# Attention values of a key step with 256 query columns, computed beside those of the next step

## The chip, the core and the metric

The kernel runs on one core of one Trainium2 chip. The metric is the device time of one execution in microseconds; the time of a kernel is the median of several executions. A profiled execution has a span (first to last instruction) and a time a little above it.

## What is computed

One transformer block over x of 4 x 1024 tokens of 128 values: a modulated layer norm, causal attention with 16 heads of 8 dimensions and rotary positions, a gated residual, a second modulated layer norm, and a mixture of 8 experts with the best two of each token. The part that matters here, cut from the reference:

```python
scores = jnp.einsum('bnqh,bnkh->bnqk', q, k) / scale
causal = jnp.tril(jnp.ones((l, l), bool))
scores = jnp.where(causal, scores, jnp.finfo(scores.dtype).min)
attn = jax.nn.softmax(scores, axis=-1)
ctx = jnp.einsum('bnqk,bnkh->bnqh', attn, v)
```

## The kernel before

It is written with explicit semaphores; each engine runs its instructions in the order of the code. Three parts follow each other: norms and projections, the attention, and the router with the experts. Only the attention is touched by the change.

**Units.** The attention goes through 16 units (`UNITS`) of four heads (`G`). A unit has 12 key steps (`KEYS`, `NQ`), each of 128 keys. Steps 0 to 3 belong to query chunk 0 (512 columns), steps 4 to 11 to chunk 1. On the diagonal only the query columns from the key block on are computed: steps 0 to 3 have 512, 384, 256 and 128 columns, steps 4 to 7 have 512, and steps 8 to 11 again 512, 384, 256 and 128.

**One step.** `score` (L1055 is its matmul) computes k times q for four heads on TensorE. A step of 512 or 384 columns has four items of one head each, a narrower one two items of two heads. Two items are computed at a time, at j = 0 and j = 2, into a ring of three PSUM banks (`SCORE_RING`); before the pair the semaphore `score_banks_free` says that enough banks are empty. ScalarE's `exp` (L589) turns each item into `probs`, which has three buffers, step q in buffer q modulo 3 (`BUFS`). On the diagonal GpSimd's `mask_diagonals` (L451) then zeroes what lies above it. `weigh_values` (L1033) multiplies `probs` by the values of the unit, four heads side by side, and adds into one bank (`B_CTX`); its last matmul raises `probs_given_back`. The first Exp of step q waits for that count to reach step q - 3: the buffer was read. After steps 3 and 11 ScalarE copies the context out (L597), and TensorE turns it (L1018).

**Between them.** TensorE also computes, a unit ahead, the scores' row maxima in pieces (`max_piece`, L997, with masks at L1003) into two pairs of banks; VectorE reduces each piece (L776) and so empties the pair. The negated maxima are turned (`turn_neg`, L1011), copied by VectorE (L797) and brought by DMA into two rows of q. `FILLS`, a table planned from the widths, says in which slot which of these is issued.

**The order of TensorE's loop.** Loop step g has four slots j. In slot j it issues, if there is one, the pair of scores of step g, in slot 1 (`VALUES_SLOT`) the values of step g - 2, and then what `FILLS` has for the slot. So the scores run two steps ahead of the values. Loop step g runs on across units: at g = 12 of a unit the scores are those of step 0 of the next one, and the values those of step 10.

**Names.** S(q,0) and S(q,2) are the two pairs of scores of step q, E(q,0) to E(q,3) its Exps, V(q) its values; "the loop step" is the one whose scores are issued.

Of the kernel before, what the change touches and what calls it, by code (L numbers as in the profile page):

```python
# [26 lines left out]
P = 128  # L27
# [3 lines left out]
CH = 512  # L31
# [24 lines left out]
def key_steps():  # L56

    out = []
    for c in range(2):
        for kb in range(CB * (c + 1)):  # L60
            out.append((c, kb, max(0, kb - CB * c) * P))
    return out


KEYS = key_steps()
NQ = len(KEYS)
# [13 lines left out]
NI = len(ITEMS)  # L80
SLOTS = G * NQ
VALUES_SLOT = 1
CTX_AT = [CB * G + 2, SLOTS + 2]


# [23 lines left out]
def vector_banks():  # L109
# [9 lines left out]
    def fill(slot, kind, unit, which):  # L119
        place[kind, unit, which] = len(place)  # L120
        fills.setdefault(slot, []).append((kind, unit, which))
# [16 lines left out]
    for s in range(SLOTS * UNITS):  # L138
# [7 lines left out]
        for c in range(2):  # L146
            if s >= CTX_AT[c] and (s - CTX_AT[c]) % SLOTS == 0:
                fill(s, CTX, (s - CTX_AT[c]) // SLOTS, c)
    fill(SLOTS * UNITS, CTX, UNITS - 1, 1)
# [7 lines left out]
def build(nc, x, w_in5, cols_in, wo, wgT, w1T, w3T, w2T, cT, wmod,  # L157
# [6 lines left out]
    with ExitStack() as ctx:  # L164
# [32 lines left out]
        def region(*tenants):  # L197

            out, sizes = {}, []
            for t in tenants:  # L200
                stack = ExitStack()
                sizes.append((sum(int(np.prod(s[1:])) * (2 if d == BF16 else 4) for _, s, d in t), t))
                for name, shape, dt in t:
                    out[name] = sb(name, shape, dt, stack)
                stack.close()
            most = max(s for s, _ in sizes)
            sb(f"region_{len(regions)}", [P, most // 4])
            regions.append(most)
            return out
# [485 lines left out]
        def _(dve):  # L695
# [70 lines left out]
            def reduce_piece(v, m):  # L766

                banks, qb, _, w, part = PIECES[m]
                at = PLACE[PIECE, v, m]
                dve.wait_ge(S["filled"], at + 1)  # L770
                n = len(banks[0])
                dst = neg[:, part, banks[0][0]::G // 2 if n == 1 else 1, qb % CB].rearrange("p (b j) -> p b j", j=n)
                src = ps[:, bank_of(at):bank_of(at) + 2, 0:n * w].rearrange("p b (j w) -> p b j w", j=n)
                if n == 1:
                    dst, src = dst[:, :, 0], src[:, :, 0]
                nc.vector.tensor_reduce(dst, src, axis=X, op=ALU.max, negate=True).then_inc(S["emptied"], 1)  # L776
# [150 lines left out]
        def _(pe):  # L927
# [93 lines left out]
            def weigh_values(u, q):  # L1021

                c, kb, off = KEYS[q]
                if q in DIAGONAL:
                    pe.wait_ge(S["mask_done"], len(DIAGONAL) * u + (DIAGONAL.index(q) + 1))
                else:
                    pe.wait_ge(S["score_banks_free"], NI * u + FIRST_ITEM[q + 1])
                if kb == 0:
                    pe.wait_ge(S["v_staged"], u + 1)
                    if u or c:  # L1030
                        pe.wait_ge(S["ctx_evac"], 2 * u + c)
                for h in range(G):
                    last = mm(ps[32 * h:32 * h + 32, B_CTX, off:], v_unit[:, u % BUFS, kb, h, :],  # L1033
                              probs[:, q % BUFS, h, off:], start=kb == 0, stop=kb == CB * (c + 1) - 1)
                    if q == NQ - 1 and h == G - 2:
                        last.then_inc(S["units_done"], 1)
                last.then_inc(S["probs_given_back"], 1)

            def score(u, q, j):

                c, kb, off = KEYS[q]
                k, w, n = u % BUFS, CH - off, FIRST_ITEM[q] + j
                if j % 2 or n >= FIRST_ITEM[q + 1]:
                    return
                if kb == j == 0:
                    pe.wait_ge(neg_loaded[c], 16 * NEG_DMAS * (u + 1))
                at = NI * u + n
                if at + 1 >= SCORE_RING:
                    pe.wait_ge(S["score_banks_free"], at + 2 - SCORE_RING)
                heads = len(ITEMS[n][1])  # L1050
                for i in range(heads):
                    for bank in range(2):
                        h = ITEMS[n + bank][1][i]
                        rows = slice(PAIR * (h // 2), PAIR * (h // 2 + 1))
                        last = mm(ps[:, (at + bank) % SCORE_RING, i * w:(i + 1) * w],  # L1055
                                  k_s[k][rows, h % 2, kb * P:(kb + 1) * P],
                                  q_s[k][rows, c * CH + off:(c + 1) * CH], start=True, stop=True)
                        if i == heads - 1:
                            last.then_inc(S["scores_ready"], 1)

            def fill_banks(slot):
                for kind, u, which in FILLS.get(slot, ()):
                    if kind == PIECE:
                        max_piece(u, which)
                    elif kind == NEG:
                        turn_neg(u, which)
                    else:
                        turn_context(u, which)
# [6 lines left out]
            for g in range(NQ * UNITS + 2):  # L1075
                for j in range(G):
                    if g < NQ * UNITS:
                        score(*divmod(g, NQ), j)
                    if g >= 2:
                        if j == VALUES_SLOT:  # L1080
                            weigh_values(*divmod(g - 2, NQ))
                        fill_banks(G * (g - 2) + j)
            fill_banks(SLOTS * UNITS)

# [160 lines left out]
```

## Time and profile before

| | us |
|---|---|
| median of 3 runs | 932.12 |
| lowest and highest | 930.16, 932.43 |
| the profiled execution's own time | 930.15 |
| its span | 928.4 |
| TensorE busy (matmuls) | 796.5, 86% of the span |
| VectorE busy | 677.3, 73% |
| ScalarE busy | 559.4, 60% |
| GpSimd busy | 369.4, 40% |

The busy shares are means over three parts with different limits. The attention runs from about 90 to 577 us. In the timelines a row is one instruction or several alike in succession (x4); a matmul on 32-bit data can be two instructions, so four matmuls of values stand as x8. Matmuls are pipelined, so that a row can start before the one above it has ended. "PEld" is the loading of weights, beside the matmuls.

### The profile page before, as it was taken

How to read it: one execution, taken by the hardware profiler on the slowest of the kernel's cores; microseconds unless marked ns; L12 is line 12 of the kernel's file. 1: busy time of each engine (PE TensorE's matmuls, PEld its weight loads, DVE VectorE, ACT ScalarE, POOL GpSimd, SP SyncE). 2: the span in 40 equal slices, each digit the busy share in tenths (PEclk: the TensorE clock that was granted, in tenths of full speed). 3: DMA queues.
4: the chain of work that ended last, by engine and by line, in shares of the span. 5: the costliest groups of instructions: out<-in, count | busy, mean ns of one | idle time of the engine just before them, and what ended most of it. 6: DMA issues, size and time to landing. Idle time of an engine off the chain costs nothing.

```text
span 928.4 us, 15177 instructions
## 1 busy us (share of the span) xinstructions
PE 796.5 (86%) x5440; PEld 468.1 (50%) x5440; DVE 677.3 (73%) x1020; ACT 559.4 (60%) x1075; POOL 369.4 (40%) x366
## 2 busy tenths in 40 slices
PE   5987889888888888888888887647999999999997
PEld 4543333333333333333333332636877877877875
DVE  5897678878787787778777750585777777777775
ACT  4921666676676667666766677844555555555553
POOL 6860122112211221112111211665666667667664
PEclk9985899999999999999999999856999999999998
DMA  6595311011101110111011000003131221221310
GB/s 209 187 291 177 135 38 35 4 38 38 37 3 37 38 37 3 37 39 37 6 33 38 2 2 1 1 3 109 62 70 47 83 72 48 80 72 52 79 35 11
DMA packets 33113, 53.98 MB, mean 58 GB/s; under 512 B 4768, under 2 KB 14496, under 8 KB 32544
## 3 DMA queue, kind: packets, MB, share of 16 engines
q1 hardware_dynamic: 31312, 50.48, 19.1%
q10 hardware_dynamic: 1744, 2.73, 0.8%
q8 instruction: 36, 0.59, 0.3%
q14 instruction: 21, 0.17, 0.1%
HBM read 37.34 MB, written 15.34 MB: 57 GB/s over the span
## 4 chain that ended last, share of the span: by engine, by line
PE 44%; POOL 20%; issue 13%; DVE 12%; ACT 9%; DMA 1%; POOLq 0%; ACTq 0%; DVEq 0%; SPq 0%
POOL gw_f L501 18%; PE ps L1033 15%; PE ps L1055 12%; PE ps L997 9%; DVE neg L776 8%; ACT probs L589 6%; PE ps L1003 2%; PE ps L1018 2%; PE ps L960 1%; PE ps L961 1%; ACT k L555 1%; ACT g_hi L672 1%; PE ps L954 1%; POOL rstd L294 1%; DVE g_f L887 1%
## 5 line engine op out<-in xcount | busy, mean ns | idle before, releaser
L776 DVE TENSOR_REDUCE neg<-ps 128x2 f32<-128x1024 f32 (+2 forms) x320 | 351.6, 1117 | 98.5 <-PE ps L1003 60.6
L589 ACT ACTIVATE probs<-ps 128x512 f32<-128x512 f32 (+2 forms) x640 | 320.5, 555 | 153.7 <-PE ps L1055 148.4
L451 POOL TENSOR_SCALAR_AFFINE_SELECT probs<-probs 128x512 f32<-128x512 f32 x128 | 81.6, 637 | 416.3 <-ACT probs L589 416.3
L501 POOL TENSOR_TENSOR gw_f<-g_f,wb 128x512 f32<-128x512 f32 x128 | 187.3, 1478 | 99.2 <-DVE g_f L887 99.1
L1055 PE MATMUL ps<-q,k 64*128 64x512 f32 (+3 forms) x768 | 150.4, 416 | 46.0 <-ACT probs L589 45.7
L997 PE MATMUL ps<-k,q 64*128 64x512 f32 (+2 forms) x640 | 146.0, 453 | 28.9 <-DVE neg L776 28.0
L1033 PE MATMUL ps<-probs,v_unit 128*32 128x512 f32 (+3 forms) x1536 | 168.1, 511 | 0.4 <-POOL probs L451 0.2
L892 DVE TENSOR_TENSOR g_lo<-gw_f,g_hi 128x512 fp32r<-128x512 f32 x128 | 115.6, 904 | 53.8 <-ACT g_hi L672 53.6
L1055 PEld LDWEIGHTS ps<-q,k 64*128 64x128 f32 x768 | 68.7, 189 | 129.2 <-ACT probs L589 122.1
L672 ACT ACTIVATE g_hi<-gw_f 128x512 fp32r<-128x512 f32 x128 | 80.7, 632 | 74.0 <-POOL gw_f L501 67.1
L997 PEld LDWEIGHTS ps<-k,q 64*128 64x128 f32 x640 | 63.0, 193 | 109.3 <-DVE neg L776 56.4
L668 ACT ACTIVATE s_f<-ps 128x512 f32<-128x512 f32 x128 | 75.8, 593 | 60.3 <-PE ps L1155 60.3
L887 DVE TENSOR_TENSOR g_f<-ps,s_f 128x512 f32<-128x512 f32 x128 | 87.5, 684 | 23.3 <-ACT s_f L668 22.1
L1153 PE MATMUL ps<-h_hi,w_hi 128*128 (+1 forms) x256 | 101.3, 396 | 2.1 <-DVE g_f L887 1.0
L1154 PE MATMUL ps<-h_lo,w_hi 128*128 (+1 forms) x256 | 101.1, 395 | 0.0
L1155 PE MATMUL ps<-h_hi,w_lo 128*128 (+1 forms) x256 | 101.1, 395 | 0.0
L1003 PE MATMUL ps<-maskb,identb 64*128 64x128 bf16 (+2 forms) x768 | 57.2, 229 | 0.0
L1153 PEld LDWEIGHTS ps<-h_hi,w_hi 128*128 128x128 f32 x256 | 48.9, 191 | 12.8 <-DVE g_f L887 1.5
L1164 PE MATMUL ps<-g_hi,w_hi 128*128 128x512 f32 x128 | 51.1, 399 | 4.0 <-DVE g_lo L892 4.0
L1155 PEld LDWEIGHTS ps<-h_hi,w_lo 128*128 128x128 f32 x256 | 48.9, 191 | 10.4
L1154 PEld LDWEIGHTS ps<-h_lo,w_hi 128*128 128x128 f32 x256 | 48.9, 191 | 10.4
L1033 PEld LDWEIGHTS ps<-probs,v_unit 128*32 128x32 f32 x1536 | 30.6, 108 | 41.0 <-issue 27.5
(115 smaller groups left out, 748.1 us busy)
## 6 DMA issues: line engine op xcount, KB each, us to landing
wb<-expert_w SPq DMA_DIRECT2D x64, 256.0 KB, 3.3
q<-q_split SPq DMA_DIRECT2D x64, 104.0 KB
k<-k_split SPq DMA_DIRECT2D x64, 96.0 KB
q_split<-qk_hi SPq DMA_DIRECT2D x16, 256.0 KB, 3.8
k_split<-qk_hi SPq DMA_DIRECT2D x16, 256.0 KB, 3.8
x_sb<-in_x SPq DMA_DIRECT2D x4, 512.0 KB, 4.3
q_split<-qk_lo SPq DMA_DIRECT2D x8, 256.0 KB, 3.7
k_split<-qk_lo SPq DMA_DIRECT2D x8, 256.0 KB, 3.8
```

Source lines behind the costliest of these rows:

```text
L501: nc.gpsimd.tensor_tensor(gw_f[:, f % AHEAD, :], g_f[:, f % AHEAD, :], wb[:, f // 2, :], ALU.mult).then_inc(S["gw_done"], 1)
L589: nc.scalar.activation(probs[:, q % BUFS, heads[0]:heads[-1] + 1, off:], ps[:, at % SCORE_RING, 0:len(heads) * (CH - off)].rearrange("p (h ...
L672: nc.scalar.activation(g_hi[:, f % AHEAD, :], gw_f[:, f % AHEAD, :], ACT.Copy).then_inc(S["ghi_done"], 1)
L776: nc.vector.tensor_reduce(dst, src, axis=X, op=ALU.max, negate=True).then_inc(S["emptied"], 1)
L887: nc.vector.tensor_tensor(g_f[:, f % AHEAD, :], ps[:, 2 * (f % 2) + 1, :], s_f[:, f % AHEAD, :], ALU.mult).then_inc(S["g_done"], 1)
L892: nc.vector.tensor_tensor(g_lo[:, f % AHEAD, :], gw_f[:, f % AHEAD, :], g_hi[:, f % AHEAD, :].bitcast(F32), ALU.subtract).then_inc(S["glo_ ...
L997: last = mm(ps[:, bank + n, 0:heads * w], q_s[k][rows(n), qb * P:(qb + 1) * P], k_s[k][rows(n), first:first + heads, c0:c0 + w], start=Tru ...
L1033: last = mm(ps[32 * h:32 * h + 32, B_CTX, off:], v_unit[:, u % BUFS, kb, h, :], probs[:, q % BUFS, h, off:], start=kb == 0, stop=kb == CB ...
L1055: last = mm(ps[:, (at + bank) % SCORE_RING, i * w:(i + 1) * w], k_s[k][rows, h % 2, kb * P:(kb + 1) * P], q_s[k][rows, c * CH + off:(c + 1 ...
L1153: mm(bank, hi[:, fs], h2_hi[:, tok], start=True, stop=False)
L1154: mm(bank, hi[:, fs], h2_lo[:, tok], start=False, stop=False)
L1155: last = mm(bank, lo[:, fs], h2_hi[:, tok], start=False, stop=True)
```

## The change

The values of a step with 256 query columns (steps 2 and 10) are no longer issued in slot 1 of their own loop step. They are issued one loop step later, in slot 1, directly ahead of the values of the step with 128 columns (3 and 11). All other steps keep their place. The waits inside `weigh_values` and `exp` are as they were.

```diff
 VALUES_SLOT = 1
+VALUES_OF = {q: () if CH - KEYS[q][2] == 2 * P else (q - 1, q) if CH - KEYS[q][2] == P else (q,) for q in range(NQ)}
...
                         if j == VALUES_SLOT:
-                            weigh_values(*divmod(g - 2, NQ))
+                            u, q = divmod(g - 2, NQ)
+                            for of in VALUES_OF[q]:
+                                weigh_values(u, of)
```

TensorE's rows in loop steps 4 and 5 of the second unit, before. The scores of step 4 stand first; `32x256` is V(2), `32x128` V(3). A line is a group of equal matmuls; numbers behind q and k tell the buffer.

```order
L1055 MATMUL ps<-q1,k1 128x512 x2
L1033 MATMUL ps<-probs,v_unit 32x256 x4
L997 MATMUL ps<-k2,q2 128x512 x2
L1055 MATMUL ps<-q1,k1 128x512 x2
L1011 MATMUL ps<-identf,neg_split 32x128
L997 MATMUL ps<-k2,q2 128x512 x2
L1003 MATMUL ps<-maskb,identb 128x2x128 x2
L1003 MATMUL ps<-maskb,identb 128x2x64 x2
L1055 MATMUL ps<-q1,k1 128x512 x2
L1033 MATMUL ps<-probs,v_unit 32x128 x4
L1055 MATMUL ps<-q1,k1 128x512 x2
```

The same place after (line numbers are one higher):

```order
L1056 MATMUL ps<-q1,k1 128x512 x2
L998 MATMUL ps<-k2,q2 128x512 x2
L1056 MATMUL ps<-q1,k1 128x512 x2
L1012 MATMUL ps<-identf,neg_split 32x128
L998 MATMUL ps<-k2,q2 128x512 x2
L1004 MATMUL ps<-maskb,identb 128x2x128 x2
L1004 MATMUL ps<-maskb,identb 128x2x64 x2
L1056 MATMUL ps<-q1,k1 128x512 x2
L1034 MATMUL ps<-probs,v_unit 32x256 x4
L1034 MATMUL ps<-probs,v_unit 32x128 x4
L1056 MATMUL ps<-q1,k1 128x512 x2
```

V(2) has moved behind the pair S(5,0), ahead of V(3); the pieces and the turned maxima (L1011) of step 4 have moved up by one place.

TensorE's rows in loop steps 12 and 13 of the second unit, before, that is, steps 0 and 1 of the next unit's scores (`q2,k2`); `32x256` is V(10), `32x128` V(11):

```order
L1055 MATMUL ps<-q2,k2 128x512 x2
L1033 MATMUL ps<-probs,v_unit 32x256 x4
L997 MATMUL ps<-k0,q0 128x384 x2
L1003 MATMUL ps<-maskb,identb 128x128 x2
L1003 MATMUL ps<-maskb,identb 128x64 x2
L1055 MATMUL ps<-q2,k2 128x512 x2
L1011 MATMUL ps<-identf,neg_split 32x128
L997 MATMUL ps<-k0,q0 128x384 x2
L1003 MATMUL ps<-maskb,identb 128x128 x2
L1003 MATMUL ps<-maskb,identb 128x64 x2
L1055 MATMUL ps<-q2,k2 128x384 x2
L1033 MATMUL ps<-probs,v_unit 32x128 x4
```

After:

```order
L1056 MATMUL ps<-q2,k2 128x512 x2
L998 MATMUL ps<-k0,q0 128x384 x2
L1004 MATMUL ps<-maskb,identb 128x128 x2
L1004 MATMUL ps<-maskb,identb 128x64 x2
L1056 MATMUL ps<-q2,k2 128x512 x2
L1012 MATMUL ps<-identf,neg_split 32x128
L998 MATMUL ps<-k0,q0 128x384 x2
L1004 MATMUL ps<-maskb,identb 128x128 x2
L1004 MATMUL ps<-maskb,identb 128x64 x2
L1056 MATMUL ps<-q2,k2 128x384 x2
L1034 MATMUL ps<-probs,v_unit 32x256 x4
L1034 MATMUL ps<-probs,v_unit 32x128 x4
```

V(10) has moved out of step 0 and stands behind S(1,0), ahead of V(11).

## Rows read from the trace of the kernel before

**Rows 1.** The page, TensorE's busy line and its granted clock in 40 slices of the span.

```profile
PE 796.5 (86%) x5440; PEld 468.1 (50%) x5440; DVE 677.3 (73%) x1020; ACT 559.4 (60%) x1075; POOL 369.4 (40%) x366
...
PEclk9985899999999999999999999856999999999998
```

**Rows 2.** Busy time by stretch: length, each engine's busy us (instructions), then TensorE's granted clock.

```profile
305.11:335.40 30.29, 26.34 (x246) 11.32 (x250) 24.34 (x32) 20.78 (x43) 6.69 (x10) 1.00 0.12 29
365.68:397.35 31.67, 27.75 (x246) 11.61 (x250) 24.38 (x32) 20.79 (x42) 5.44 (x9) 0.95 0.12 28
379.70:383.10 3.40, 3.08 (x14) 0.77 (x14) 2.36 (x2) 2.24 (x5) 0.00 (x0) 0.50 0.01 2
```

**Rows 3.** Waits between 305.11 and 335.40: waiter <- waited for: total us, times, longest.

```profile
ACT probs L589 <- PE ps L1055: 10.5, 15, 1.4
...
PE ps L1055 <- ACT probs L589: 2.5, 6, 0.6
```

**Rows 4.** Timeline, TensorE, steps 4 and 5: start us, us, instruction, [idle before <- releaser].

```profile
313.56 0.50 PE L997 MATMUL ps<-k,q 64*128 64x512 f32 x2
...
314.22 0.64 PE L1033 MATMUL ps<-probs,v_unit 128*32 128x256 f32 x8
314.79 0.50 PE L997 MATMUL ps<-k,q 64*128 64x512 f32 x2
315.12 0.40 PE L1055 MATMUL ps<-q,k 64*128 64x512 f32 x2
...
316.61 0.50 PE L997 MATMUL ps<-k,q 64*128 64x512 f32 x2 [0.88 <-DVE neg L776]
...
317.10 0.48 PE L1055 MATMUL ps<-q,k 64*128 64x512 f32 x2
317.51 0.43 PE L1033 MATMUL ps<-probs,v_unit 128*32 128x128 f32 x8
318.27 0.50 PE L1055 MATMUL ps<-q,k 64*128 64x512 f32 x2 [0.33 <-ACT probs L589]
```

**Rows 5.** Timeline, ScalarE, steps 4, 5 and 7 of the same unit.

```profile
314.32 2.32 ACT L589 ACTIVATE probs<-ps 128x512 f32<-128x512 f32 x4 [0.79 <-PE ps L1055]
317.62 1.79 ACT L589 ACTIVATE probs<-ps 128x512 f32<-128x512 f32 x3 [0.97 <-PE ps L1055]
...
321.64 1.09 ACT L589 ACTIVATE probs<-ps 128x512 f32<-128x512 f32 x2 [0.28 <-PE ps L1055]
```

**Rows 6.** Timeline, VectorE, step 4 of the same unit.

```profile
314.10 2.46 DVE L776 TENSOR_REDUCE neg<-ps 128x2 f32<-128x1024 f32 x2 [0.57 <-PE ps L997]
```

**Rows 7.** Timeline, the last context copy, TensorE and ScalarE.

```profile
576.48 0.42 PE L1033 MATMUL ps<-probs,v_unit 128*32 128x128 f32 x8 [0.24 <-POOL probs L451]
577.00 0.60 ACT L597 ACTIVATE cat<-ps 128x512 f32<-128x512 f32 x1 [1.28 <-PE ps L1033]
```

**Rows 8.** Timeline, VectorE, steps 0 and 1 of the next unit.

```profile
335.12 2.29 DVE L776 TENSOR_REDUCE neg<-ps 128x4 f32<-128x1024 f32 x2 [0.51 <-PE ps L1003]
...
338.04 0.96 DVE L776 TENSOR_REDUCE neg<-ps 128x2 f32<-128x768 f32 x1 [0.46 <-PE ps L1003]
```

**Rows 9.** Timeline, TensorE, steps 0 and 1 of the next unit.

```profile
337.46 0.44 PE L997 MATMUL ps<-k,q 64*128 64x384 f32 x2 [0.53 <-DVE neg L776]
...
337.84 0.42 PE L1055 MATMUL ps<-q,k 64*128 64x384 f32 x2
338.19 0.42 PE L1033 MATMUL ps<-probs,v_unit 128*32 128x128 f32 x8
338.55 0.50 PE L997 MATMUL ps<-k,q 64*128 64x512 f32 x2
...
338.98 0.42 PE L1055 MATMUL ps<-q,k 64*128 64x384 f32 x2
```

**Rows 10.** Timeline, ScalarE, step 1 of the next unit.

```profile
338.29 0.87 ACT L589 ACTIVATE probs<-ps 128x384 f32<-128x384 f32 x2 [0.46 <-PE ps L1055]
339.44 0.49 ACT L589 ACTIVATE probs<-ps 128x384 f32<-128x384 f32 x1 [0.28 <-PE ps L1055]
```

## The prediction

> **What bounds the kernel now.** First the page: in the attention slices TensorE is busy to eight or nine tenths and TensorE's clock is nearly always the full one; over the span it is 86% busy [rows 1]. That alone would say that TensorE sets the pace and that one edge less between groups of matmuls is pure gain. The next view, the busy time by stretch, speaks against it. One unit of four heads takes 30.29 us (from one unit's first Exp to the next's), and in it TensorE is busy 26.34, VectorE 24.34 and ScalarE 20.78 us [rows 2]: nobody is full. The waits of that unit show why: ScalarE waits 10.5 us in 15 pieces for scores, and other rows of that view have TensorE wait in turn [rows 3]. The pace is set by round trips: scores fill two of three banks, ScalarE's Exp empties one, the next scores start. I call step q's score pairs S(q,0) and S(q,2), its Exps E(q,0) to E(q,3), its values V(q). In the timeline around step 5, S(5,0) starts at 317.10 and ends at 317.58, E(5,0) starts at 317.62, 0.04 later, takes 0.60 (one follows another after 0.49, as the 1.09 of two shows), and S(5,2) starts at 318.27, 0.05 after its end, having waited 0.33 [rows 4, 5]. From there on each row of the unit follows from the one before it.
>
> So a change here has to be read from who waits for V. Exp of step q writes a buffer of `probs` that V(q-3) read: there are three. Before, V(2) stands in loop step 4, one whole step before E(5,0) needs its buffer, and V(10) stands one step before E(1,0) of the next unit needs it. After, both stand in the very step that needs them.
>
> **The change part by part.** Nothing is added or taken away: the same matmuls, weight loads, Exps, masks and DMAs. Sixteen units move V(2), and sixteen move V(10); the last V(10) has no next unit behind it. On SP and POOL nothing is moved past anything. The masks of steps 2 and 10 are needed later than before, so they cannot become a wait.
>
> *What is taken out of loop step 4.* V(2) goes from 314.22, where it held TensorE 0.57 us up to the next row's start. The piece behind it and S(4,2) move ahead. S(4,2) needs E(4,0) emptied: 314.32 + 0.60 + 0.05 = 314.97, against 315.12, so it gains 0.15. The next piece, at 316.61, waited 0.88 for VectorE [rows 4], whose two reductions run from 314.10 to 316.56 without a stop and were started by a piece ahead of V(2) [rows 6]. That piece therefore stays at 316.61, and S(5,0) at 317.10. Gain: nothing; the cover that swallows it is VectorE's pair of reductions.
>
> *What is put into loop step 5.* V(2) starts where V(3) started, at 317.51. It takes 0.64 [rows 4] and ends at 318.15. What ScalarE needs to react to the end of such a block is seen where the last context copy waits: the block from 576.48 ends at 576.90, the copy starts at 577.00, so 0.10 [rows 7]; after scores it is 0.04. I take 0.09: E(5,0) starts at 318.24 in place of 317.62, **0.62 late**. V(3), behind V(2), ends by 317.51 + 0.57 + 0.43 = 318.51, before S(5,2) can start (318.24 + 0.60 + 0.05 = 318.89), so it is not on the path. Queued behind the wait on ScalarE are E(5,1) to E(5,3) and the context copy, and on TensorE S(5,2) and the piece behind it, for which VectorE waits. All are 0.62 late. I followed the unit from there to its end and found no wait for anything that is not itself late by as much; the delay is kept. The bounds: 0.57 with 0.04 in place of 0.09, and below that only if the block's own end is modelled late: a join might save the 0.15 of edge that I work out below, which gives 0.42 at the least.
>
> *Loop step 12, the next unit's step 0.* V(10) leaves the place ahead of a piece that feeds VectorE: two reductions take 2.29 from 335.12, of 1.23 (half of 2.46) and 0.96, so 0.10 of it is waiting for the piece [rows 6, 8]. With V(10) gone this **gains 0.10** for the piece at 337.46 and S(1,0) at 337.84 [rows 9].
>
> *Loop step 13.* V(10) starts 0.35 behind S(1,0) (338.19 against 337.84), takes 0.64 like V(2) [rows 4], and 0.09 on E(1,0) starts: 1.08 behind S(1,0), where it was 338.29 - 337.84 = 0.45. S(1,2) needs it emptied: 1.08 + 0.49 + 0.05 = 1.62. TensorE's own queue reaches S(1,2) after 0.35 + 0.57 (V(10), as V(2)) + 0.36 (V(11), to the row at 338.55) + 0.43 (the piece, to 338.98) = 1.71. Before it was 338.98 - 337.84 = 1.14 [rows 9, 10]. So S(1,2) is 0.48 (if the queue is shorter than its rows) to 0.57 late; I take **0.52**, and 0.42 with the gain of 0.10.
>
> *The edge saved.* A block of 256 columns takes 0.57 to the next row's start, one of 128 takes 0.36 [rows 4, 9]: 0.21 for 128 columns, so 0.15 of each is edge. Joining two saves at most that, and only where TensorE's queue is the limit; that is the 0.48 of the last paragraph. At step 5 it is worth nothing. The Trainium skill (TensorEngine Tiling (Array Packing), Key Properties) says that a change of tiling mode drains TensorE, which speaks for joining the blocks; the trace agrees that an edge costs something.
>
> The sum: 16 x 0.62 + 15 x 0.42 = 9.9 + 6.3 = 16.2 us. The profiled execution took 930.15 us (span 928.4): 946.4. The median of the three is 932.12, so 948.3 by it. Between the two I say 947.
>
> **The rivals.**
> 1. *The edge decides.* If ScalarE could bear the later E(5,0) and E(1,0), and TensorE's queue were the limit, each pair would save 0.15: 32 x 0.15 = 4.8, giving 925 to 927. For it speaks the 86% of the page. Against it: S(5,2) waited 0.33 for ScalarE with nothing else queued ahead of it, so a later Exp is a later S(5,2) at once. It would decide only if ScalarE had an Exp in hand longer than the 0.62; at 317.62 it had been idle 0.97 [rows 5]. This is the case that ends faster.
> 2. *Partly absorbed.* Some wait later in the unit that I read as bound to TensorE is bound to something that is not late, and swallows one of the two delays. Then it is 16 x 0.62 or 15 x 0.42 alone: 936.5 to 940 on the profiled execution, 938.5 to 942 by the median. For it: VectorE has waits in nearly every step, so its chain might have room. Against it: those are VectorE waiting, not being waited for.
> 3. *The clock falls more often.* Three times within the sixteen units the granted clock is half for 3.4 us (one of them stands in the rows); such a unit, from 365.68, takes 31.67 and not 30.29 [rows 2, 10]: 1.4 us each. In rows, the half-clock stretch begins at 379.70, after step 4's waits of TensorE. The change opens a longer wait at that very place and another at step 13. If every unit had one, it would be 13 x 1.4 = 18 more: 965; one or two more give 948.5 to 951. The Trainium skill (TensorE: Matmul & The Clock Gate, HAM oscillation) warns that idle gaps let the clock drop and that it is then paid repeatedly. It would speak for this rival; the trace agrees that a unit with such a stretch is longer by 1.4 us.
> 4. *Waits hidden anyway.* V(2) moved within a step that has room: no change, 930 to 933. Against it are the same rows as against rival 1.
>
> **How the numbers follow.** Forecast 0.74; rival 1 0.04; rival 2 0.11; rival 3 with a clock loss in most units 0.07; rival 4 0.04. The forecast's own bounds are 16 x 0.42 + 15 x 0.38 = 12.4 below (942.6 on the profiled execution) and 16 x 0.63 + 15 x 0.47 = 17.1 above (949.2 by the median), with one or two half-clock stretches more, 952. The range goes down to 940 to take in the nearer part of rival 2: 940 to 952. What a measurement of this kernel can tell from no change is about 0.3%, 2.8 us. Faster 0.04, within it 0.04, slower 0.92, from the same cases.
>
> **What would show it.** In the changed kernel's trace: ScalarE's Exps of step 5 wait for the values, not for scores, and start about 1.1 us behind S(5,0) and not 0.52; the same at step 1, 1.08 and not 0.45; the stretch in step 4 with no values does not end sooner, and TensorE's wait for VectorE there grows from 0.88 to about 1.3; a unit without a half-clock stretch takes 31.3 us in place of 30.29. The forecast is wrong if a unit comes out under 30.8 us, if the joined blocks take clearly less than 0.57 + 0.43, or if the count of half-clock stretches leaves two to five.

## The result, and the profile after

| | before | after |
|---|---|---|
| median, us (8 runs each) | 932.46 | 955.46 |
| lowest and highest, us | 930.16, 934.55 | 952.58, 960.83 |
| span of the profiled execution, us | 928.4 | 959.6 |
| TensorE's granted clock, mean of the span | 0.945 | 0.921 |

The ratio of the times is 1.0255, with a 95% interval of 1.0226 to 1.0285: 2.5% slower. 947 was forecast, in a range of 940 to 952. The sign and the first mechanism were right. The size was not: the median lies 3.5 us above the range, and the step that missed is the one on the clock (below). The profiled execution of the changed kernel took 961.36 us, the longest of its ten, and that of the kernel before 930.15, about its lowest, so the two traces lie 31.2 us apart where the medians lie 23.0. A second comparison, on another chip, gave 1.0242 (1.0157 to 1.0327), below as e11_after_again.

The busy line and the clock line of the changed kernel's page stand beside [rows 1]. TensorE's share has hardly moved, but the clock line now has an 8 in one slice out of three or four of the attention:

```profile
PE 815.2 (85%) x5440; PEld 479.1 (50%) x5440; DVE 674.0 (70%) x1020; ACT 559.6 (58%) x1075; POOL 368.8 (38%) x366
...
PEclk9985789989998998999899997875999999999998
```

The busy time by stretch beside [rows 2]: a unit at full clock, a unit with a half-clock stretch in it, and such a stretch itself, at a granted clock of 0.50, that is 1.2 GHz of 2.4. (Length, then each engine's busy time with its instructions in brackets, then the granted clock.)

```profile
384.07:415.25 31.18, 26.24 (x246) 11.53 (x246) 24.15 (x32) 20.77 (x43) 5.42 (x9) 1.00 0.11 28
350.59:384.07 33.48, 28.96 (x246) 12.36 (x245) 24.19 (x32) 20.78 (x42) 5.42 (x9) 0.90 0.11 27
363.50:370.32 6.82, 6.24 (x38) 2.13 (x32) 3.24 (x3) 3.78 (x8) 0.00 (x0) 0.50 0.02 5
```

A clean unit takes 31.18 us in place of 30.29, at the same busy times: 0.89 of pure waiting. A unit with a half-clock stretch takes 33.48; the stretch is 6.8 us long, where it was 3.4, and it costs 2.3 us in place of 1.4.

The waits of the clean unit, beside [rows 3]:

```profile
ACT probs L590 <- PE ps L1056: 8.5, 11, 1.4
...
PE ps L1056 <- ACT probs L590: 3.6, 8, 0.6
...
ACT probs L590 <- PE ps L1034: 2.7, 2, 1.6
```

The last row is new. Twice in the unit ScalarE waits for L1034, the values, 2.7 us together, and only 11 of its waits are for scores (8.5 us), where 15 were (10.5 us).

TensorE around step 5, beside [rows 4]:

```profile
394.26 0.51 PE L1056 MATMUL ps<-q,k 64*128 64x512 f32 x2 [0.45 <-ACT probs L590]
394.69 0.28 PE L1012 MATMUL ps<-identf,neg_split 128*32 128x128 f32 x1
395.80 0.50 PE L998 MATMUL ps<-k,q 64*128 64x512 f32 x2 [0.82 <-DVE neg L777]
...
396.29 0.48 PE L1056 MATMUL ps<-q,k 64*128 64x512 f32 x2
396.70 0.86 PE L1034 MATMUL ps<-probs,v_unit 128*32 128x256 f32 x16
398.11 0.50 PE L1056 MATMUL ps<-q,k 64*128 64x512 f32 x2 [0.56 <-ACT probs L590]
```

ScalarE there, beside [rows 5], and VectorE, beside [rows 6]:

```profile
393.61 2.27 ACT L590 ACTIVATE probs<-ps 128x512 f32<-128x512 f32 x4 [0.79 <-PE ps L1056]
397.46 1.78 ACT L590 ACTIVATE probs<-ps 128x512 f32<-128x512 f32 x3 [1.59 <-PE ps L1034]
```

```profile
393.38 2.36 DVE L777 TENSOR_REDUCE neg<-ps 128x2 f32<-128x1024 f32 x2 [0.56 <-PE ps L998]
```

S(5,0) starts at 396.29. The joined values (x16, with V(2) in front) follow at 396.70 and E(5,0) starts at 397.46, 1.17 behind S(5,0); before it was 0.52. Its idle time has grown from 0.97 to 1.59 and is ended by L1034. S(5,2) then starts 1.82 behind S(5,0), and 1.17 before. TensorE still waits 0.82 for VectorE in step 4 at 395.80: the 0.57 us of V(2) that left step 4 bought almost nothing. Where they went is the 0.45 that S(4,2), at 394.26, now waits for ScalarE. The two reductions of VectorE last 2.36 in place of 2.46, as the second no longer waits for its piece.

Steps 0 and 1, TensorE beside [rows 9] and ScalarE beside [rows 10]:

```profile
385.94 0.44 PE L998 MATMUL ps<-k,q 64*128 64x384 f32 x2 [0.50 <-DVE neg L777]
...
386.32 0.41 PE L1056 MATMUL ps<-q,k 64*128 64x384 f32 x2
386.67 0.86 PE L1034 MATMUL ps<-probs,v_unit 128*32 128x256 f32 x16
387.46 0.50 PE L998 MATMUL ps<-k,q 64*128 64x512 f32 x2
...
387.98 0.44 PE L1056 MATMUL ps<-q,k 64*128 64x384 f32 x2
```

```profile
384.07 2.27 ACT L590 ACTIVATE probs<-ps 128x512 f32<-128x512 f32 x4 [1.37 <-PE ps L1056]
387.44 1.51 ACT L590 ACTIVATE probs<-ps 128x384 f32<-128x384 f32 x3 [1.09 <-PE ps L1034]
```

S(1,0) at 386.32, E(1,0) at 387.44: 1.12 later, and 0.45 before. S(1,2) comes at 387.98, 1.66 behind S(1,0) in place of 1.14.

### The profile page after: what moved, and what is told of

Same layout as the page of the kernel before. It is cut to its first block, busy times and chain, and to the rows that moved or that the text cites. A ratio compares the mean times of both kernels' runs of the same rounds, so it can differ in the third digit from the quotient of the medians.

```text
span 959.6 us, 15177 instructions
## 1 busy us (share of the span) xinstructions
PE 815.2 (85%) x5440; PEld 479.1 (50%) x5440; DVE 674.0 (70%) x1020; ACT 559.6 (58%) x1075; POOL 368.8 (38%) x366
## 4 chain that ended last, share of the span: by engine, by line
PE 44%; POOL 19%; issue 14%; DVE 11%; ACT 9%; DMA 2%; POOLq 0%; ACTq 0%; DVEq 0%; SPq 0%
POOL gw_f L502 17%; PE ps L1034 16%; PE ps L1056 12%; PE ps L998 8%; DVE neg L777 8%; ACT probs L590 6%; PE ps L1004 2%; PE ps L1019 2%; DMA x_sb<-in_x 1%; PE ps L961 1%; PE ps L962 1%; DVE stats L283 1%; ACT k L556 1%; ACT g_hi L673 1%; PE ps L955 1%
## 5 line engine op out<-in xcount | busy, mean ns | idle before, releaser
L1056 PE MATMUL ps<-q,k 64*128 64x512 f32 (+3 forms) x768 | 159.0, 438 | 60.5 <-ACT probs L590 60.5
L1034 PE MATMUL ps<-probs,v_unit 128*32 128x512 f32 (+3 forms) x1536 | 170.8, 535 | 0.2 <-POOL probs L452 0.2
L1056 PEld LDWEIGHTS ps<-q,k 64*128 64x128 f32 x768 | 71.0, 195 | 161.1 <-ACT probs L590 147.3
L998 PEld LDWEIGHTS ps<-k,q 64*128 64x128 f32 x640 | 65.6, 201 | 97.0 <-DVE neg L777 55.4
L888 DVE TENSOR_TENSOR g_f<-ps,s_f 128x512 f32<-128x512 f32 x128 | 87.5, 684 | 23.3 <-ACT s_f L669 22.1
L1034 PEld LDWEIGHTS ps<-probs,v_unit 128*32 128x32 f32 x1536 | 35.2, 113 | 39.8 <-issue 20.4
L1158 PEld LDWEIGHTS ps<-h_hi,w_lo 128*128 128x128 f32 x256 | 48.9, 191 | 10.5
```

The lines of the kernel that those rows point to most:

```text
L888: nc.vector.tensor_tensor(g_f[:, f % AHEAD, :], ps[:, 2 * (f % 2) + 1, :], s_f[:, f % AHEAD, :], ALU.mult).then_inc(S["g_done"], 1)
L998: last = mm(ps[:, bank + n, 0:heads * w], q_s[k][rows(n), qb * P:(qb + 1) * P], k_s[k][rows(n), first:first + heads, c0:c0 + w], start=Tru ...
L1158: last = mm(bank, lo[:, fs], h2_hi[:, tok], start=False, stop=True)
```

## The experiments

The theories: **A**, a unit is longer because E(5,0) and E(1,0) wait for the values that give their buffer back; **B**, its rival, the values cost by where they stand in TensorE's queue; **C**, the rest of the loss is half-clock stretches, brought by TensorE's idle time in step 4; **D**, its rival, those are chance.

All experiments are read by the length of a unit at full clock, taken from one unit's first Exp to the next's, and by how many of the units 1 to 14 hold a half-clock stretch. The stretches are those of one profiled execution of each kernel. The time alone would mislead, as the part behind the attention is not equally long in each execution. On the chips of the first four and of the last three runs the kernel before spread from 929.7 to 947.8 us and from 929.5 to 948.0, with a mean granted clock from 0.946 down to 0.928; those executions left no trace, so where they lost it is not shown.

| kernel | unit at full clock | units 1 to 14 with a stretch | times |
|---|---|---|---|
| before | 30.27 to 30.29 | 3 | 932.46 |
| after | 31.16 to 31.19 | 6 | 955.46 |
| e1_after_4bufs | 30.43 to 30.47 | 2 | 938.38, beside 934.88 |
| e2_after_fill | 31.14 to 31.19 | 0 | 950.79, beside 934.88 |
| e3_before_fill | 30.28 to 30.29 | 1 | 940.51, beside 934.88 |
| e4_only_step2 | 30.82 to 30.85 | 0 | 943.54, beside 934.88 |
| e5_only_step10 | 30.60 to 30.64 | 1 | 943.31 in one run, beside 930.48 |
| e6_end_of_step | 29.97 to 29.99 | 0 | 920.79, beside 930.48 |
| e7_after_fill_step4 | 31.14 to 31.20 | 0 | 958.57 in one run, beside 930.48 |
| e8_after_fill_step0 | 31.14 to 31.19 | 6 | 966.15 in one run, beside 930.48 |
| e9_joined_early | 30.06 to 30.08 | 1 | 927.44, beside 934.23 |
| e10_before_4bufs | 30.27 to 30.29 | 4 | 934.48 in one run, beside 934.23 |
| e11_after_again | 31.15 to 31.20 | 5 | 954.11, beside 934.23 |

(Unit 14, the last in front of the final one, has fewer pieces; its 29.2 to 30.4 us are left out of the first column.)

### The wait taken away: four buffers

```diff
+PBUFS = 4
...
-            [("probs", [P, BUFS, G, CH], F32)
+            [("probs", [P, PBUFS, G, CH], F32)
...
-                if n == FIRST_ITEM[q] and NQ * u + q >= BUFS:
-                    act.wait_ge(S["probs_given_back"], NQ * u + q + 1 - BUFS)
+                if n == FIRST_ITEM[q] and NQ * u + q >= PBUFS:
+                    act.wait_ge(S["probs_given_back"], NQ * u + q + 1 - PBUFS)
```

The other places of `probs` take step q modulo 4 likewise, and `cat` and `bias_rows` move into a part of SBUF that is free during the attention; ScalarE waits for one DMA more ahead of the attention. Its control is the same edit in the order before.

> The changed order with four buffers of `probs` in place of three, so that the Exp of step q waits for V(q-4); two small tensors are moved in SBUF to make room. Theory A (the late Exp costs: the joined values release the buffer that E(5,0) and E(1,0) wait for): E(5,0) starts again within 0.1 us of the end of S(5,0), a unit at full clock takes 30.0 to 30.3 us in place of 31.17, and the half-clock stretches fall back to about three of 3.4 us: 926 to 934 us. Rival B (the pair of value blocks costs where it stands, by being longer in TensorE's queue, and step 4 by TensorE's idle stretch): a unit stays near 31.1 us and the time at 952 to 960.

> The order before with four buffers of `probs`, made as in the first experiment: its control. Theory A: no Exp waited for its buffer before, so a unit stays at 30.27 us at full clock. Any other unit time would mean that the room made in SBUF changes something by itself, and the 30.43 to 30.47 of the changed order with four buffers would have to be read against it.

With four buffers, the changed order's unit is 30.47 us, and its control's 30.27:

```profile
338.68:369.15 30.47, 26.07 (x246) 11.49 (x246) 24.15 (x32) 20.78 (x43) 5.44 (x9) 1.00 0.12 30
```

```profile
340.18:370.45 30.27, 26.33 (x246) 11.31 (x248) 24.33 (x32) 20.77 (x42) 5.42 (x9) 1.00 0.12 30
```

Of the 0.89 us, 0.7 is the wait for the buffer. ScalarE around step 5 shows it gone, with TensorE above it (L1059 are the scores, L1037 the values, L593 the Exps here):

```profile
350.81 0.48 PE L1059 MATMUL ps<-q,k 64*128 64x512 f32 x2
351.21 0.86 PE L1037 MATMUL ps<-probs,v_unit 128*32 128x256 f32 x16
352.00 0.50 PE L1059 MATMUL ps<-q,k 64*128 64x512 f32 x2
```

```profile
351.31 1.82 ACT L593 ACTIVATE probs<-ps 128x512 f32<-128x512 f32 x3 [0.91 <-PE ps L1059]
```

E(5,0) at 351.31 is 0.50 behind S(5,0), as before the change, and waits for scores again. Theory A holds for the bulk; its unit of 30.0 to 30.3 us does not, nor does its time of 926 to 934 (938.38; behind the last Exp the profiled execution, the longest of its ten, took 359.2 us, and 352.7 before). The 0.16 to 0.20 that remain are TensorE's queue in step 1:

```profile
340.93 0.42 PE L1059 MATMUL ps<-q,k 64*128 64x384 f32 x2
341.29 0.86 PE L1037 MATMUL ps<-probs,v_unit 128*32 128x256 f32 x16
342.07 0.49 PE L1001 MATMUL ps<-k,q 64*128 64x512 f32 x2
...
342.50 0.42 PE L1059 MATMUL ps<-q,k 64*128 64x384 f32 x2
```

S(1,2) starts at 342.50, 1.57 behind S(1,0), with no wait ahead of it: the joined values and a piece are simply in its way (1.14 before). Part of it comes back in step 0, where S(1,0) is earlier. So rival B had a share too: 0.2 of the 0.9.

### One move at a time

```diff
-VALUES_OF = {q: () if CH - KEYS[q][2] == 2 * P else (q - 1, q) if CH - KEYS[q][2] == P else (q,) for q in range(NQ)}
+VALUES_OF = {q: () if q == 2 else (q - 1, q) if q == 3 else (q,) for q in range(NQ)}
```

and with 10 and 11 in place of 2 and 3.

> Only V(2) is moved next to V(3); V(10) stays in its own step. Theory A: a unit at full clock takes 30.27 + 0.54 = 30.8 us (E(5,0) late by what the changed kernel shows there), 16 units 8.6 us, so 941 us and what the half-clock stretches add or take. If the delay of step 5 were swallowed later in the unit, the unit would take 30.3.

> Only V(10) is moved next to V(11); V(2) stays. Theory A with the two delays adding: the changed kernel's unit is 0.90 longer than the one before (31.17 against 30.27) and step 2 alone gave 0.56, so this unit takes 30.27 + 0.34 = 30.6 us at full clock. If the two delays shared something, it would be 30.3 or 31.1.

```profile
341.82:372.66 30.84, 26.26 (x246) 11.43 (x250) 24.24 (x32) 20.77 (x43) 5.42 (x9) 1.00 0.12 29
```

```profile
337.19:367.79 30.60, 26.28 (x246) 11.43 (x245) 24.25 (x32) 20.78 (x42) 5.44 (x9) 1.00 0.12 29
```

Step 2 alone costs 0.56 us a unit, step 10 alone 0.33, and the sum is the 0.89 of both. The delays add, and nothing later in the unit swallows either: rival 2 of the prediction falls. The first of them shows something else. In step 4 its TensorE waits as in the changed kernel, 0.46 and 0.82 us:

```profile
351.68 0.50 PE L1056 MATMUL ps<-q,k 64*128 64x512 f32 x2 [0.46 <-ACT probs L590]
352.11 0.28 PE L1012 MATMUL ps<-identf,neg_split 128*32 128x128 f32 x1
353.21 0.51 PE L998 MATMUL ps<-k,q 64*128 64x512 f32 x2 [0.82 <-DVE neg L777]
```

None of its units 1 to 14 has a half-clock stretch all the same. So neither a longer unit nor these waits alone bring one.

### The half clock

The matmul that turns the maxima stands where TensorE then waits for VectorE, so it can be repeated there without cost. The repeats write the same values to the same place.

```diff
+                for _ in range((2, 4)[c == 0] - 1):
+                    tp(ps[0:G * 2 * CB, bank, 0:P], neg_split[:, c].rearrange("p h s q -> p (h s q)").bitcast(F32), identf[:])
                 tp(ps[0:G * 2 * CB, bank, 0:P], neg_split[:, c].rearrange("p h s q -> p (h s q)").bitcast(F32), identf[:]
                    ).then_inc(S["filled"], 1)
```

Both the changed kernel (e2_after_fill) and the one before (e3_before_fill) were given them. For step 4 alone the range is `range(3 * (c == 0))`, for step 0 alone `range(3 * (c == 1))`.

> The changed kernel, with the matmul that turns the maxima (L1012) written four times in a row in step 4 and twice in step 0; the repeats write the same values to the same place and stand where TensorE then waits for VectorE. Theory C (some 10 us of the loss are half-clock stretches, which follow TensorE's idle stretches in steps 4 and 5): the half-clock stretches of units 1 to 14 become fewer or go, a unit stays at 31.2 us, the time falls to 942 to 947. Rival D (the half clock comes from something else, or the stretches are a matter of chance): the time stays at 952 to 960, or rises by the repeats, 0.1 us each.

> The changed kernel with the repeats (four in a row) in step 4 alone. If the half-clock stretches come from TensorE's idle stretch in step 4, which ends about 2 us ahead of where they begin, they go here as with all repeats: no unit from 1 to 14 above 31.3 us. If step 0's idle stretch matters as much, about as many units as before stay at 33.5.

> The changed kernel with the repeats (four in a row) in step 0 alone. If step 4 is the cause, five to seven of the units 1 to 14 take 33.5 us, as in the changed kernel. Four repeats there may last longer than TensorE's wait (0.5 us), so a unit may be 0.1 to 0.2 us longer.

> The kernel before, with the same repeats. Theory C: the three half-clock stretches at 1.4 us each go, 4 us less: 926 to 929. Rival D: 932 or a little above.

Step 4 of a unit of e2_after_fill, on TensorE (L1013 are the repeats):

```profile
318.95 0.50 PE L1058 MATMUL ps<-q,k 64*128 64x512 f32 x2 [0.45 <-ACT probs L590]
319.38 0.50 PE L1013 MATMUL ps<-identf,neg_split 128*32 128x128 f32 x3
319.72 0.27 PE L1014 MATMUL ps<-identf,neg_split 128*32 128x128 f32 x1
320.49 0.51 PE L998 MATMUL ps<-k,q 64*128 64x512 f32 x2 [0.49 <-DVE neg L777]
```

The wait for VectorE falls from 0.82 to 0.49 and everything else stands where it stood. From unit 1's first Exp to the end of unit 14 in the changed kernel, and to 2.2 us past it with the repeats:

```profile
125.48:574.95 449.47, 382.64 (x3376) 165.74 (x3374) 337.39 (x433) 290.84 (x589) 84.38 (x133) 0.95 0.10 26
```

```profile
121.77:559.50 437.73, 373.17 (x3437) 164.42 (x3436) 337.26 (x433) 292.99 (x592) 84.83 (x133) 1.00 0.11 27
```

With all repeats, or with those of step 4 alone, the clock is full over the whole stretch; with those of step 0 alone six units have their 6.8 us at half clock:

```profile
309.34:340.49 31.15, 26.53 (x249) 11.73 (x248) 24.16 (x32) 20.78 (x42) 6.68 (x10) 1.00 0.11 29
```

```profile
350.55:384.04 33.49, 29.28 (x249) 12.60 (x249) 24.20 (x32) 20.79 (x42) 5.44 (x9) 0.90 0.11 26
```

A clean unit is as long in all of these kernels (31.14 to 31.20 us), so nothing but the stretches differs: the half-clock stretches of the changed kernel need the wait in step 4, and go when it is shortened to 0.49. To the end of unit 14 the kernel with all repeats takes 435.5 us and the changed one 449.5, 14.0 more; 6 x 2.3 = 13.8 is the price of its six stretches. The wait is needed, but it is not enough, as e4_only_step2 has it and has no stretch.

Nor are they mere chance (D). In the changed kernel they begin at 138.2, 203.1, 298.6, 363.5, 459.1 and 523.9 us, that is, 65 and 96 us apart in turn, and the same two distances come back in e8_after_fill_step0 and e11_after_again; in the kernel before and in e10_before_4bufs they are all 92.2 us apart. So the rhythm of the unit has a part in which units are hit. What sets these distances no run here shows.

The expected time did not come: 950.79 and 958.57, not 942 to 947. The part behind the last Exp took 363.5 and 369.2 us in the profiled executions, where it took 353.9 in the changed kernel's and 352.7 in the one before. There the clock was lower too, 0.91 against 0.93:

```profile
575.73:928.40 352.67, 308.47 (x1402) 251.77 (x1394) 244.57 (x404) 186.62 (x330) 224.54 (x165) 0.93 0.20 54
```

```profile
587.27:950.80 363.53, 316.51 (x1402) 258.43 (x1394) 243.64 (x404) 186.31 (x331) 224.05 (x165) 0.91 0.20 53
```

```profile
586.89:956.10 369.21, 320.60 (x1402) 261.24 (x1394) 243.71 (x404) 186.41 (x331) 224.12 (x165) 0.91 0.19 52
```

In the order before (e3_before_fill), the repeats left one stretch of the three in units 1 to 14, and gave no gain in time: 1.0068 (1.0015 to 1.0120). Its profiled execution, 946.69, was the longest of its ten, with 369.8 us behind the last Exp. Whether the repeats help there is not settled.

Why the experts' part loses its clock stays open too. It is not the chip alone: on the chip of e5 to e8 the kernel before stayed within 930.0 to 932.2, while e5_only_step10, e7 and e8 took 362.5, 369.2 and 361.6 us behind the last Exp, and e6_end_of_step 352.5. All four kernels with repeats are long there (361.6 to 369.8), but so are e1, e4 and e5 without any (359.2 to 362.5). That the repeats, or the time at which the attention ends, bring this loss is a rival that no run rules out; so the gain of the repeats is shown for the attention, not for the whole kernel.

### Later, but not too late

```diff
-                        if j == VALUES_SLOT:
+                        if j == (3 if (g - 2) % NQ in (2, 10) else VALUES_SLOT):
                             weigh_values(*divmod(g - 2, NQ))
```

> The order before, but V(2) and V(10) go from slot 1 to slot 3 of their own loop step, ahead of what the plan of bank fills has there: later in the queue, yet still one step ahead of the Exp that needs the buffer. Theory A: moving them costs nothing, as the Exps wait for scores as before, and S(4,2) and the piece of step 0 come earlier: a unit takes 30.1 us, 30.27 at most. Rival B (any move of the values out of slot 1 costs): 30.5 us or more.

This is the kernel before with V(2) and V(10) moved by two slots, not by four: behind S(4,2) and S(0,2), still in their own loop step.

```profile
332.30:362.27 29.97, 26.32 (x246) 11.28 (x245) 24.23 (x32) 20.77 (x42) 5.42 (x9) 1.00 0.13 30
```

```profile
341.95 0.50 PE L1055 MATMUL ps<-q,k 64*128 64x512 f32 x2 [0.46 <-ACT probs L589]
342.38 0.64 PE L1033 MATMUL ps<-probs,v_unit 128*32 128x256 f32 x8
...
343.49 0.51 PE L997 MATMUL ps<-k,q 64*128 64x512 f32 x2 [0.25 <-DVE neg L776]
...
343.98 0.48 PE L1055 MATMUL ps<-q,k 64*128 64x512 f32 x2
```

```profile
344.49 1.78 ACT L589 ACTIVATE probs<-ps 128x512 f32<-128x512 f32 x3 [0.92 <-PE ps L1055]
```

V(2) at 342.38 now fills the time in which TensorE would wait for VectorE (0.25 left of 0.88). E(5,0), at 344.49, is 0.51 behind S(5,0) and waits for scores. The unit takes 29.97 us, even less than expected. 920.79 us against 930.48, a ratio of 0.9910 (0.9883 to 0.9938): faster than both kernels, with no half-clock stretch in the units. Whether they are gone because the wait is filled, or because the unit has another length, this run does not tell apart.

```diff
-                        if j == VALUES_SLOT:
-                            weigh_values(*divmod(g - 2, NQ))
+                        u, q = divmod(g - 2, NQ)
+                        if j == (3 if q in (2, 10) else VALUES_SLOT):
+                            for of in {2: (2, 3), 3: (), 10: (10, 11), 11: ()}.get(q, (q,)):
+                                weigh_values(u, of)
```

> The pairs joined, but one loop step earlier: V(2) and V(3) together in slot 3 of V(2)'s own loop step, V(10) and V(11) likewise. Theory A: joining as such costs nothing once no Exp waits for the pair; E(5,0) and E(1,0) start within 0.1 us of the end of their scores, and a unit takes 29.8 to 30.1 us (29.98 with V(2) alone in that slot). If the longer pair delays the queue in step 0 (its values, then the turned maxima, then a piece), up to 30.2. Rival B (a joined pair costs wherever it stands, as with four buffers 0.16 us a unit): 30.1 to 30.3 or more.

```profile
334.65:364.71 30.06, 26.03 (x246) 11.45 (x245) 24.23 (x32) 20.78 (x42) 5.42 (x9) 1.00 0.12 30
```

Joined, but ahead of the Exps that need the buffers, the pair costs nothing like the 0.89: 30.06 us, 0.2 less than before and 0.1 more than with V(2) and V(10) alone in that slot. The time is 0.9927 of the one before (0.9886 to 0.9968). E(5,0) waits for scores again: S(5,0) starts at 346.43 and E(5,0) at 346.94. Joining is therefore not what made the changed kernel slow, nor does it gain anything here. Though the wait in step 4 is filled in this kernel too, one of its units has a half-clock stretch of 3.4 us.

### The changed kernel once more

> The changed kernel once more, on this chip, for the spread of its half-clock stretches: each unit from 1 to 14 takes either 31.2 us or 33.5 us, by theory C. Its time is 945 us plus 2.3 us for each unit with a stretch, less the 4 us of stretches that the kernel before has: 952 to 961.

Five units with a stretch in this execution, six in the first; 954.11 us, from 952.69 to 960.76. Its profiled execution took 954.80 us, close to the median of the first comparison. Unit 0 takes 31.7 us in it, not 35.2, the units 1 to 14 together 447.0, not 449.5, and the part behind the attention 353.2, not 353.9: these are the 6.6 us between the two profiled executions.

## Why the prediction was right and wrong

**What bounds the kernel: right.** The busy times of a unit did not change by more than 0.2 us, and its length did by 0.89. E(5,0) and E(1,0) wait for the values, as said, and four buffers take 0.7 of it away; the other 0.2 is TensorE's queue, which the sum had in it at step 1 only as the larger of two ways to the same start.

**Step 4: nothing, was forecast; 0.10 was gained.** From E(4,0) to S(5,0) it was 317.10 - 314.32 = 2.78 us and is 396.29 - 393.61 = 2.68. I had taken the pair of reductions as running without a stop, but 2.46 for two of 1.23 hides the overlap of one with the next; in the changed kernel they take 2.36. The row could not show that the second waited a tenth for its piece. The wait of 1.3 us for VectorE that I named as a sign did not come: it is 0.82, and 0.45 more stands ahead of S(4,2). TensorE idles 1.27 us in step 4 where it was 0.88, but in two parts.

**Step 5: 0.62 late was forecast, 0.65 measured** (1.17 - 0.52). With the 0.10 of step 4 that makes 0.55; step 2 alone gave 0.56.

**Step 0: a gain of 0.10 was forecast, 0.19 measured**: E(0,0) to S(1,0) was 337.84 - 335.40 = 2.44 and is 386.32 - 384.07 = 2.25. The same misreading of an overlap.

**Step 1: 0.52 late was forecast, 0.52 measured** (1.66 - 1.14). Net of step 0 that is 0.33, and step 10 alone gave 0.33.

**The sum** for a unit was forecast as 0.62 + 0.42 = 1.04 and is 0.89; over units 1 to 14 that is 12.5 us. Up to here the forecast was about 2 us too high, so the miss upwards is all in the next step.

**The step that failed** is the one on the clock. The sum kept the three half-clock stretches of 1.4 us as they were (the trace has a fourth, in the last unit, that I had not counted), and the bounds allowed for one or two more at that price; rival 3, with a stretch in most units, had 0.07. What came lies between: the number in units 1 to 14 goes from three to six, or to five in e11_after_again, and each costs 2.3. In the profiled execution, from the first Exp of unit 1 to that of unit 15, the changed kernel takes 449.47 us and the one before 427.26 (549.30 - 122.04), 22.2 more: 12.5 of waits, 6 x 2.3 = 13.8 of new stretches, less the 3 x 1.4 = 4.2 of old ones, which is 22.1. The last unit, from its first to its last Exp's end, goes from 26.4 to 30.8 us, with a granted clock of 0.79 from 574.95 to 608 where it was 0.95 from 549.30 to 581; it has two stretches of 6.8 us where it had one of 3.4. The rest of the 31.2 us of span is unit 0, 35.2 in place of 32.1 with a stretch of 6.8 us in it, 1.1 us behind the attention and 0.3 in front of it. An execution near the median has less of it, as e11_after_again shows: there the span is 24.7 us longer than before, 12.5 by the waits of units 1 to 14, 7.2 by their half-clock stretches, net of the old ones, and 4.4 by the last unit. The count of six in the profiled execution is outside the two to five that I had named, so that sign of being wrong came. The price was taken from stretches that the change itself lengthened: I named the place, a longer idle stretch in step 4 and another in step 1 of the next unit, and still priced it by the old rows. That the wait in step 4 is needed for them is shown; why they became longer and more frequent is not.

**The rivals.** The edge (rival 1) exists, 0.14 us: the pair of 256 and 128 columns takes 387.46 - 386.67 = 0.79 to the next row's start where 0.57 + 0.36 = 0.93 were separate. The joined row is 0.86 us long and not the 1.00 of the two, which was one of my signs of being wrong; it decided nothing, as E(5,0) waits for V(2) alone, which stands in front. The Trainium skill (TensorEngine Tiling (Array Packing), Key Properties) says that a change of tiling mode drains TensorE; the edge agrees with that, and was no reason to expect a gain. Rival 2 fell by the two single moves, rival 4 by the time itself. Rival 3 was the one that I gave too little.

## What to carry to other kernels

Before work is moved to a later place in a queue, ask which buffer it gives back and how far ahead that buffer is needed: the slack here was one loop step, and two slots of it were free (a unit 0.3 us shorter) while the full step cost 0.9. Work that fills a wait of TensorE can be worth more than the time that it takes: a wait of 0.82 us shortened to 0.49 took 14 us of half-clock cost out of the attention. So do not price the clock with the stretches of the old order, when the change alters where TensorE idles. And when an effect is tested, read the length of the repeated unit in the trace: against those 14 us stood 10 to 15 us more behind the attention, and the time of the whole kernel hardly shows them.

## What the runs showed of the hardware

- The loss to a half-clock stretch is not fixed. One of 3.4 us cost 1.4 (kernel before) and one of 6.8 us cost 2.3 (changed kernel); both begin 12.7 to 14.2 us behind the unit's first Exp.
- Whether it comes hangs on little: three matmuls of 0.1 us each, in a wait of 0.8 us, took it out of all of units 1 to 14 of the changed kernel (e2_after_fill, e7_after_fill_step4). Yet the same wait, unfilled, brought none in e4_only_step2. The Trainium skill (TensorE: Matmul & The Clock Gate, HAM oscillation) describes such falling and rising of the clock as the cost of idle gaps, in a kernel whose gaps are DMA waits of several microseconds. The runs agree in so far as a shorter wait took the falls away; but here the longest wait of TensorE in units 1 to 14 was 0.88 us before and 0.82 in the changed kernel, so far shorter gaps were enough.
- The experts' part, the same code in all kernels, took from 352.3 us (e10_before_4bufs) to 369.8 us (e3_before_fill). Where it took 369.2 (e7_after_fill_step4), the granted clock was 0.91 and not 0.93, and of the 16.5 us more than before (352.7), 12.1 are busy time of TensorE; the rest is not shown to come from the clock.
